# ScalarE scales half of a chunk's rows in the second norm phase of a graph network

## What was changed

Of the first scaling in `norm_phase2`, the multiply of each row of 64 by its inverse root, VectorE does rows 8 to 15 of a partition. Rows 0 to 7 are done by ScalarE, in place, one activation for each row with the inverse root as its scale, in a new stage `scale` between `root2` and `clip`. `turn`, the transpose that reads the scaled rows, waits for both.

```diff
+BY_ACT = J // 2
...
+        act_scaled = s.sem("act_scaled")
...
             def scale(c, j, n, age):
                 dve.wait_ge(rsigma, c + 1)
-                a3 = wide(a[:, j, :], n)
-                nc.vector.tensor_tensor(a3, a3, bc(var[0:n, j, :], [n, J, D], 2), ALU.mult).then_inc(scaled, 1)
+                a3 = wide(a[:, j, :], n)[:, BY_ACT:, :]
+                nc.vector.tensor_tensor(a3, a3, bc(var[0:n, j, BY_ACT:], [n, J - BY_ACT, D], 2),
+                                        ALU.mult).then_inc(scaled, 1)
...
             def turn(c, j, n, age):
                 pe.wait_ge(scaled, c + 1)
+                pe.wait_ge(act_scaled, c + 1)
                 if age >= 1:
                     pe.wait_ge(clipped, c)
...
+            def scale(c, j, n, age):
+                act.wait_ge(rsigma, c + 1)
+                for i in range(BY_ACT):
+                    rows = a[0:n, j, i * D:(i + 1) * D]
+                    last = nc.scalar.activation(rows, rows, ACT.Copy, scale=var[0:n, j, i:i + 1])
+                last.then_inc(act_scaled, 1)
+
...
-            over_chunks(act, [(store, 4), (root, 1), (square2, 3), (square, 0), (root2, 3), (clip, 1)])
+            over_chunks(act, [(store, 4), (root, 1), (square2, 3), (square, 0), (root2, 3), (scale, 1), (clip, 1)])
```

## The program it belongs to

```python
h = _sage_conv(h, src, dst, W2l, b2l, W2r, n)     # (sum of messages)/degree @ W2l.T + b2l + h @ W2r.T
h = relu(_layer_norm(h, g2, beta2))               # (h - mu) * rsqrt(var + EPS) * g + b
h = h + res
...
x = _layernorm(x + h, axis=-1)
```

## Baseline

| | |
|---|---|
| time, median of 3 | 4053.07 us (4051.58 to 4056.35) |
| time of the profiled execution | 4053.5 us |
| its span in the profile | 4051.8 us |
| busy in the span: TensorE, VectorE, ScalarE, GpSimd | 79%, 72%, 22%, 60% |
| granted TensorE clock, mean | 0.905 of full speed |
| second norm phase, first L1243 to last L1243 | 2086.3 to 2510.0 us, 49 chunks |

### Profiler output for the unedited kernel

The page is one execution under the profiler, slowest core; times in us unless marked ns, Lnnn a source line. Parts: engine busy times, 40 slices in busy tenths (PEclk is TensorE's granted clock), DMA queues, the critical chain, the costliest instruction groups (busy, mean ns, idle before and its releaser), DMA issues. The chain is left out here.

```text
span 4051.8 us, 99590 instructions
## 1 busy us (share of the span) xinstructions
PE 3187.4 (79%) x22136; PEld 2626.9 (65%) x22136; DVE 2911.5 (72%) x8590; ACT 873.3 (22%) x1455; POOL 2415.5 (60%) x2442
## 2 busy tenths in 40 slices
PE   4888884888886766888878888576774888889876
PEld 2555553777785656777778887455553777774475
DVE  7777774888888976888879999111113888887597
ACT  0333331000004650000014444233330000002254
POOL 0577775777745766777714444677776777720164
PEclk7999997999997878999889999688776999999898
DMA  2444442666657984444457775566665444439796
GB/s 59 137 142 153 146 142 68 128 126 125 123 115 297 413 324 107 123 123 125 119 174 237 240 236 181 157 185 184 184 182 87 120 125 123 124 108 405 277 341 247
DMA packets 621757, 709.89 MB, mean 175 GB/s; under 512 B 127124, under 2 KB 482860, under 8 KB 621320
## 3 DMA queue, kind: packets, MB, share of 16 engines
q1 hardware_dynamic: 337824, 490.63, 35.8%
q10 hardware_dynamic: 207432, 160.92, 11.9%
q0 software_dynamic: 76128, 54.08, 9.6%
HBM read 340.20 MB, written 365.04 MB: 174 GB/s over the span
## 5 line engine op out<-in xcount | busy, mean ns | idle before, releaser
L921 PE MATMUL m_ps<-m_x,m_same 128*128 x9372 | 1414.2, 302 | 240.8 <-DVE m_same L883 92.6
L921 PEld LDWEIGHTS m_ps<-m_x,m_same 128*128 128x128 f32 x9372 | 1264.1, 202 | 391.2 <-issue 345.8
L892 DVE SCALAR_TENSOR_TENSOR m_sums<-m_sums,early_goes_on,m_ps 128x128 f32<-128x128 f32 (+1 forms) x2343 | 804.8, 343 | 212.7 <-PE m_ps L921 180.0
L883 DVE TENSOR_SCALAR m_same<-m_iota,early_local 128x256 f32<-128x256 f32 x2343 | 880.5, 376 | 33.5 <-PE m_ps L921 25.5
L867 POOL DMA_INDIRECT m_x<-z,early_src x782 | 739.2, 945 | 238.6 <-issue 176.1
L1014 POOL DMA_INDIRECT recs<-n_rec_val,n_rec_idx x391 | 402.0, 1028 | 425.8 <-DVE n_rec_val L999 184.3
L751 POOL DMA_INDIRECT sorted<-g_rec,so_place x391 | 383.3, 980 | 279.8 <-DVE so_place L699 164.5
L1485 POOL DMA_INDIRECT re_xg<-x,re_src x424 | 400.3, 944 | 164.1 <-issue 119.8
L867 POOL DMA_INDIRECT m_x<-msg,early_message x391 | 369.4, 945 | 119.2 <-issue 87.5
L1508 DVE TENSOR_TENSOR re_m<-re_ps_o,re_weight 128x128 f32<-128x128 f32 x212 | 61.8, 291 | 478.6 <-PE re_ps_o L1541 447.7
L1790 POOL TENSOR_TENSOR fi_a<-fi_a,fi_xin 128x1024 f32<-128x1024 f32 (+1 forms) x49 | 118.0, 2411 | 324.7 <-DMA fi_xin<-x 263.5
(11 more groups left out here) (241 smaller groups left out, 5328.0 us busy)
## 6 DMA issues: line engine op xcount, KB each, us to landing
sums<-m_sums SPq DMA_DIRECT2D x782, 64.0 KB
sums<-m_sums ACTq DMA_DIRECT2D x780, 64.0 KB
sums<-m_sums SPq DMA_DIRECT2D x391, 65.0 KB
sums<-m_sums ACTq DMA_DIRECT2D x390, 65.0 KB
n_tin<-sums SPq DMA_DIRECT2D x48, 520.0 KB
so_xf<-in_x_dram SPq DMA_DIRECT2D x48, 512.0 KB
z<-so_zl SPq DMA_DIRECT2D x48, 512.0 KB
lin<-so_zl SPq DMA_DIRECT2D x48, 512.0 KB
```

Of the source, the lines that this page charges most:

```text
L883: nc.vector.tensor_scalar(same[:, k % 4, :], iota[:, :], path.local[:, ds(s, 1)], None, ALU.is_equal).then_inc(same_made, 1)
L892: nc.vector.scalar_tensor_tensor(sums[:, k, :, :], sums[:, (k + 7) % 8, :, :], path.goes_on[:, ds(s, 1)], ps[k % 4][:, :, LEAD:LEAD + W], ...
L921: last = nc.tensor.matmul(ps[k % 4][:, h, 0:LEAD + W], same[:, k % 4, h * P:(h + 1) * P], x[:, ds(at[s % AHEAD] * W, LEAD + W)], start=Tru ...
```

## Expected

A two-chunk loop through TensorE, VectorE and ScalarE was to bound the stage: 16.6 us plus 2.3 for scales, 18.9, or 9.47 a chunk against 8.89; 28 us more over 48 chunks gives 4081 us, between 4060 and 4104 in 8 of 10 cases.

## Timing with the edit

New time over old: 1.011, so slower.

The kernel after takes 4090.09 us (4083.22 to 4109.85, four executions), the kernel before 4053.64 (four as well): 1.011 times as long in the comparison, 95% interval 1.009 to 1.0129. It is slower, as forecast, by 36 us between the two medians, whose own ratio is 1.009.

What follows compares the result with a forecast made beforehand.

Steps and rivals of the forecast that it cites:

- The direction: Whole kernel: slower with chance 0.86, within 0.2% 0.05, faster 0.09.
- a loop over two chunks: Bias matmul through VectorE's add, second root, scales and transpose of a, back to TensorE: 18.9 us, 9.47 a chunk.
- The scales: Eight ScalarE activations behind the second root: 0.29 us each, 2.3 for eight, as an estimate.
- The way from the linear product to the transposes of x: From the bias matmul (L1302) to the x transposes being free to start on TensorE: 5.95 us.
- TensorE's idle time: TensorE close behind VectorE before the change, idling only 0.44 and 0.53 us a chunk.
- From the start of add_x to the end of the add: L1269 to the end of the next L1250 on VectorE: 7.7 us, less 0.55 is 7.15.
- the pair of rows I took: One chunk before the change, from one bias matmul (L1302) to the next: 8.89 us.
- The low end of the forecast: At 0.21 us a scale, the loop takes 9.3 us a chunk, 20 us more in all.
- the prediction's own terms: The pieces of the two-chunk loop, 16.6 us without the scales.
- VectorE waits inside the loop: VectorE and the rest of TensorE wait inside the loop of 9.47 us a chunk.
- The other side that I had named: Loop has misread slack, VectorE stays the bound with 0.55 us less a chunk: 4028 us; chance of faster 0.09.
- The 0.55 us a chunk: Half of VectorE's 1.22 us multiply goes: 26 us over 48 chunks if nothing else binds.

Runs made afterwards that it cites:

- a second comparison: The change run once more, unchanged, against a kernel before of 4047.01 us: 4090.45 us, ratio 1.011.

## Review

### Why the prediction was right, and what was wrong in it

**The direction, and the main cause.** The prediction said that VectorE would save half a multiply and lose more, because TensorE's transpose of a must now wait for eight ScalarE activations that start only behind the second root, and that this closes a loop over two chunks: linear product, products back, transposes of x, add_x, the rest of VectorE's chunk up to the add, square and second root on ScalarE, scales, transpose of a, linear product. That is shown. (The second root also waits for a reduction on VectorE right behind the add, which ends within 0.05 us of the square.) With the scales moved two places ahead in ScalarE's order, nothing else changed, the kernel took 4027.33 us, 22 us less than before the change (ratio 0.9939). With the scales kept late but aimed at a spare tile and not waited for, VectorE doing all rows, it took 4046.08 us, as before the change (ratio 0.9992); with the one wait put back, 4113.98 us (ratio 1.0156). So the cause is that TensorE waits for scales in a late place, and not that ScalarE does them.

**The size: near in sum, by two errors of opposite sign, so in part by luck.** I forecast 28 us more; the medians differ by 36, and by 43 in a second comparison.

- The loop was mis-sized. I had 18.93 us for two chunks (9.47 each) against 8.89 before, 28 us over 48 chunks of 2048 nodes. In an execution of the change whose clock stayed full it takes 18.30 us, and the stage 439.9 against 423.7 us: 16 us more. The scales were the largest error: I took 0.29 us each, 2.3 for eight with 0.06 to the transpose behind them, 2.36, where 2.10 was measured (0.24 from one start to the next). The way from the linear product to the transposes of x was 5.78, not 5.95: I had taken TensorE's idle time from the row of its matmuls (0.44 us), whose ends are modelled in the profile; the weight loads of the same place show 0.63 idle. From the start of add_x to the end of the add it was 7.06, not 7.15. The chunk before was 8.83 us on average (423.7 / 48), not the 8.89 of the pair of rows I took.
- The low end of the forecast was added up wrongly. With 0.21 us for a scale I gave 9.3 us a chunk and 20 us in all; the prediction's own terms, 16.63 us and eight times 0.21, make 18.3 for two chunks, 9.16 each and 13 us in all. The measured 0.24 would have given 9.27 and 18 us.
- TensorE's clock was left out. The prediction counted the waits as time only. In the first profiled execution of the change TensorE waited some 2.3 us before the transpose of a in every second chunk, and behind 16 of 22 such waits the clock fell for part of the linear product: a bias matmul took 0.63 us and not 0.38, the whole product up to 3.9 us and not 2.2, and two chunks 9.72 + 10.22 = 19.94 us and not 18.3. That stage took 467.0 us, 27.1 more than at full clock, of which these 16 make 26. With eight idle matmuls to fill the wait the clock stayed at 1.00 and the kernel took 4063.98 us (ratio 1.0035, 14 us over before): what the loop alone costs.

So of some 40 us the loop is 14 to 16, by two measurements. The rest goes with the clock: up to 27 us in this stage, by execution. The eight executions of the change bear this out: the four of 4096 us and more had a granted clock of 0.898 to 0.900 over the whole kernel, the four below 4085 one of 0.903 to 0.908. How much of the 40 the clock takes in the median execution was not profiled. In the slowest profiled execution 13 us more lay outside the stage, in phases that the change doesn't touch; why was not tried.

**The bound on VectorE.** "VectorE waits inside the loop" was right: its busy time in the same 100 us went from 98.28 to 83.94, and 88.55 at full clock. The other side that I had named, VectorE staying the bound at 4028 us, 25 less than before, is what the kernel does once the loop is opened: 4027.33 us, 22 less than the kernel before beside it. The 0.55 us a chunk that half the multiply should save was near as well: 1.22 us became 0.69, and with the loop open the chunk went from 8.83 to 8.33 us. The Trainium skill, page "VectorE: DVE Perf Modes", section "The TRN2 errata", gives (N + 151) / 0.96 ns for a float32 add of two tensors, 691 ns for 512 elements; the trace has 692 for this multiply.

**The price of a scale.** With four rows on ScalarE in place of eight the kernel took 4050.52 us, no different from before (0.9995 to 1.0015), and two chunks 17.62 us. Each scale in the late place costs 0.24 us in a loop of two chunks, so 0.12 us a chunk, and each row taken from VectorE saves 0.07 us of its work. At four rows the loop, 8.81 us a chunk, is already longer than VectorE's work, 8.83 - 0.27 = 8.56, so nothing is gained. By these prices, as an estimate, the two meet at two to three rows, near 8.7 us; that kernel was not run.

### What to carry to other kernels

Work moved to an idle engine is paid by its place in that engine's order: ask what the instruction ahead of it waits for, and follow the loop from there through every engine's fixed order until it comes back to itself, over more than one chunk if it must. Divide by the chunks that it spans, and look for a place where the engine idles and the inputs are already there: here two places earlier in a list turned 36 us lost into 22 gained. Where a change makes TensorE wait, check the granted clock too, and test with idle matmuls in the wait whether it has a part.

### What the hardware showed that I had not expected

- The clock fell though TensorE was busy 84.85 us of 100 and no wait before the transpose of a was longer than 2.33 us in its matmul rows. In another execution of the same program the waits were 0.94 to 1.92 us, TensorE was busy 84.12 us of 100 and the clock stayed at 1.00. The stage is 467.0 or 439.9 us long by this. The length of a wait alone does not decide: in the first execution 6 of the 22 long waits, 2.33 us among them, were followed by a linear product at full speed. The Trainium skill, page "TensorE: Matmul & The Clock Gate", section "A second HAM failure mode: psum-queue depth-cycling", tells of a bf16 kernel in which frequent short idles between groups of matmuls made the clock swing; the first of these executions agrees, the second shows such idles without it. What decides between the two courses is open: no run fixed the lengths of the waits.
- Around a slow linear product the waits were uneven, 2.33 and 0.36 us; at full clock they drifted within the stage, from 0.94 and 1.92 us to 1.39 and 1.46 and apart again. Whether uneven waits keep the clock falling was not tried.
- The eight executions of the change, over two groups, spread by 41 us (4068.95 to 4109.85), the six with the waits filled by idle matmuls by 10 us.
- Short ScalarE activations with a factor per partition from a tile (128 x 64, float32, in place) start every 0.24 us and take 0.33 us each.
